# Relu values between the last tiles of an aggregation, and a narrower fifth node chunk, in a graph network with a mixture of experts

### What is the reference?

```python
def _gcn_conv(x, W, b, src, dst, norm, n):
    msgs = x[src] * norm[:, None]
    agg = jax.ops.segment_sum(msgs, dst, num_segments=n)
    return agg @ W + b
...
x = _gcn_conv(x_all, W1, b1, src, dst, norm, n)    # 1250 nodes, 512 -> 2048
z = jax.nn.relu(x)
z = _gcn_conv(z, W2, b2, src, dst, norm, n)        # 2048 -> 512
```

### What does the change do?

The last four scaled tiles (numbers 8 to 11, 256 columns each) each get a place of their own in `agg_f`, which has room for two tiles of 512 columns. VectorE finishes tiles 0 to 7 before it scales the last four one after the other; then it finishes two of these, makes the relu's `z_b` and `z_l` of the first chunk, and finishes the other two. TensorE waits for the scaled tiles before the first `layer_2`, and for the finished ones before the fifth chunk of `layer_1`. In the fifth chunk `layer_1`, the relu and what follows it take 226 columns (the nodes that are real) rather than 256; `layer_2` is as before.

```diff
+        def scaled_at(n):
+            if n < 2 * KT:
+                return agg_f[:, n % 2, :]
+            return agg_f[:, n % KT // 2, n % 2 * 256:n % 2 * 256 + NCH[2][1]]
+
+        nodes_in = lambda c: min(ZC, N - c * ZC)
...
             def scale(n):
-                m, lo, w = places[n]
+                m, lo, w, at_f = places[n]
                 v.wait_ge(agg_ps, n + 1)
                 if n >= 2:
-                    v.wait_ge(agg_done, n - 1)
...
+                    v.wait_ge(agg_done, n - 1 if n < 2 * KT else 2 * KT)
+                V.tensor_tensor(at_f, ps[:, n % 8, 0:w], dinv_row[:, lo:lo + w], ALU.mult).then_inc(agg_scaled, 1)
+
+            def finish(n):
+                m, lo, w, at_f = places[n]
+                v.wait_ge(agg_scaled, n + 1)
+                V.tensor_copy(agg_b[:, m, lo:lo + w], at_f)
+                v.wait_ge(agg_round, n + 1)
+                V.tensor_tensor(agg_l[:, m, lo:lo + w], at_f, agg_r[:, m, lo:lo + w].bitcast(F32),
+                                ALU.subtract).then_inc(agg_done, 1)
 
             scale(0)
-            for n, (m, lo, w) in enumerate(places):
-                if n + 1 < len(places):
+            for n in range(2 * KT):
+                if n + 1 < 2 * KT:
                     scale(n + 1)
...
+                finish(n)
+            for n in range(2 * KT, 3 * KT):
+                scale(n)
...
+            finish(2 * KT)
+            finish(2 * KT + 1)
+            hidden(0, 0)
+            finish(2 * KT + 2)
+            finish(2 * KT + 3)
             with v.Fori(0, HG - 1) as g:
-                hidden(g, 0)
                 for c in range(1, NZ):
                     hidden(g, c)
                     add_up(g, c - 1)
                 rest_w1(g + 1)
                 add_up(g, NZ - 1)
                 rest_w2(g + 1)
-            hidden(HG - 1, 0)
+                hidden(g + 1, 0)
...
             def layer_1(g, c):
-                nodes = slice(c * ZC, (c + 1) * ZC)
+                nodes = slice(c * ZC, c * ZC + nodes_in(c))
...
-                        T.matmul(ps[:, 4 + (c * HQ + h) % 4, 0:ZC], W1_r[:, k, cols], agg_r[:, k, nodes], start=k == 0, stop=False)
+                        T.matmul(ps[:, 4 + (c * HQ + h) % 4, 0:nodes_in(c)], W1_r[:, k, cols], agg_r[:, k, nodes], start=k == 0, stop=False)
...
                 for c in range(1, NZ):
+                    if c == NZ - 1:
+                        pe.wait_ge(agg_done, len(NCH) * KT)
                     layer_1(g, c)
                     if c == 1:
                         pe.wait_ge(w2_rest, g + 1)
-                        pe.wait_ge(agg_done, len(NCH) * KT)
+                        pe.wait_ge(agg_scaled, len(NCH) * KT)
                     layer_2(g, c - 1)
```

More of the change, by code:

```diff
@@ L656, in _ @@
                     act.wait_ge(agg_scaled, n + 1)
-                    s.activation(agg_r[:, m, lo:lo + w], agg_f[:, n % 2, 0:w], ACT.Copy).then_inc(agg_round, 1)
+                    s.activation(agg_r[:, m, lo:lo + w], scaled_at(n), ACT.Copy).then_inc(agg_round, 1)
                     n += 1
@@ L669, in hidden @@
                     act.wait_ge(z_ps, n + 2)
-                    s.activation(z_f[:, h, :], ps[:, 4 + (c * HQ + h) % 4, 0:ZC], ACT.Relu,
+                    w = nodes_in(c)
+                    s.activation(z_f[:, h, 0:w], ps[:, 4 + (c * HQ + h) % 4, 0:w], ACT.Relu,
                                  bias=b1_now[:, h:h + 1]).then_inc(z_relu, 1)
                     act.wait_ge(z_relu, n + 1)
-                    s.activation(z_r[:, c % 2, h, :], z_f[:, h, :], ACT.Copy).then_inc(z_round, 1)
+                    s.activation(z_r[:, c % 2, h, 0:w], z_f[:, h, 0:w], ACT.Copy).then_inc(z_round, 1)
             act.wait_ge(ld_small, 48)
@@ L986, in _ @@
             v.wait_ge(dinv_rows, 3)
-            places = [(m, lo, w) for lo, w in NCH for m in range(KT)]
+            places = [(m, lo, w, scaled_at(n)) for n, (m, lo, w) in enumerate((m, lo, w) for lo, w in NCH for m in range(KT))]
             def scale(n):
-                m, lo, w = places[n]
+                m, lo, w, at_f = places[n]
                 v.wait_ge(agg_ps, n + 1)
                 if n >= 2:
-                    v.wait_ge(agg_done, n - 1)
-                V.tensor_tensor(agg_f[:, n % 2, 0:w], ps[:, n % 8, 0:w], dinv_row[:, lo:lo + w],
-                                ALU.mult).then_inc(agg_scaled, 1)
+                    v.wait_ge(agg_done, n - 1 if n < 2 * KT else 2 * KT)
[7 more added lines that the diff above has]
+                                ALU.subtract).then_inc(agg_done, 1)
             scale(0)
-            for n, (m, lo, w) in enumerate(places):
-                if n + 1 < len(places):
+            for n in range(2 * KT):
+                if n + 1 < 2 * KT:
                     scale(n + 1)
[L1002 to L1006, removed]
+                finish(n)
+            for n in range(2 * KT, 3 * KT):
+                scale(n)
             def hidden(g, c):
@@ L1011, in hidden @@
                     v.wait_ge(z_relu, n + 1)
-                    V.tensor_copy(z_b[:, c % 2, h, :], z_f[:, h, :])
+                    w = nodes_in(c)
+                    V.tensor_copy(z_b[:, c % 2, h, 0:w], z_f[:, h, 0:w])
                     v.wait_ge(z_round, n + 1)
-                    V.tensor_tensor(z_l[:, c % 2, h, :], z_f[:, h, :], z_r[:, c % 2, h, :].bitcast(F32),
+                    V.tensor_tensor(z_l[:, c % 2, h, 0:w], z_f[:, h, 0:w], z_r[:, c % 2, h, 0:w].bitcast(F32),
                                     ALU.subtract).then_inc(z_done, 1)
@@ L1401, in layer_1 @@
                     for k in range(KT):
-                        T.matmul(ps[:, 4 + (c * HQ + h) % 4, 0:ZC], W1_r[:, k, cols], agg_r[:, k, nodes], start=k == 0, stop=False)
+                        T.matmul(ps[:, 4 + (c * HQ + h) % 4, 0:nodes_in(c)], W1_r[:, k, cols], agg_r[:, k, nodes], start=k == 0, stop=False)
                     for k in range(KT):
                         for w, a in ((W1_b, agg_l), (W1_l, agg_b)):
-                            last = T.matmul(ps[:, 4 + (c * HQ + h) % 4, 0:ZC], w[:, k, cols], a[:, k, nodes],
+                            last = T.matmul(ps[:, 4 + (c * HQ + h) % 4, 0:nodes_in(c)], w[:, k, cols], a[:, k, nodes],
                                             start=False, stop=k == KT - 1 and w is W1_l)
```

### What did one profiled run look like?

The page is one execution under the profiler, slowest core; times in us unless marked ns, Lnnn a source line. Parts: engine busy times, 40 slices in busy tenths (PEclk is TensorE's granted clock), DMA queues, the critical chain, the costliest instruction groups (busy, mean ns, idle before and its releaser), DMA issues.

```text
span 870.6 us, 18874 instructions
## 1 busy us (share of the span) xinstructions
PE 807.1 (93%) x7264; PEld 717.4 (82%) x7305; DVE 616.7 (71%) x915; ACT 435.5 (50%) x623; POOL 267.1 (31%) x282
## 2 busy tenths in 40 slices
PE   1999989999999999996299999999999999999994
PEld 0668877877778777885299999999999999999994
DVE  7995475566655666698686677666867778878881
ACT  1743233444434444244265567566665666766761
POOL 4010020000000000463124363545546466455553
PEclk9999999999999999997589999999999999999998
DMA  4000200111001100734399687879788798889821
GB/s 142 1 2 9 89 1 1 48 48 48 24 24 48 48 0 0 266 117 134 97 377 303 226 262 235 261 261 287 222 269 256 273 295 242 272 274 274 299 74 19
DMA packets 73552, 133.41 MB, mean 153 GB/s; under 512 B 8364, under 2 KB 12792, under 8 KB 73524
## 3 DMA queue, kind: packets, MB, share of 16 engines
q1 hardware_dynamic: 66980, 119.85, 41.1%
q0 software_dynamic: 6544, 13.18, 6.6%
HBM read 122.69 MB, written 12.54 MB: 155 GB/s over the span
## 4 chain that ended last, share of the span: by engine, by line
PE 41%; issue 18%; POOL 15%; DMA 12%; DVE 8%; ACT 2%; POOLq 1%; SPq 0%; DVEq 0%; ACTq 0%
DMA out<-rows_out,idx_put 12%; PE ps L1416 8%; PE ps L1405 7%; POOL held L520 6%; PE ps L1317 5%; PE ps L1402 4%; PE ps L1419 3%; POOL idx_now L528 3%; PE ps L1463 3%; PE ps L1365 2%; PE ps L1523 2%; POOL grow L532 2%; POOL grow L531 1%; POOL idx_put L545 1%; PE ps L1528 1%
## 5 line engine op out<-in xcount | busy, mean ns | idle before, releaser
L1115 DVE TENSOR_TENSOR w_l<-raw,w_r 128x2048 bf16<-128x2048 f32 x94 | 213.3, 2284 | 0.3 <-ACT w_r L687 0.3
L687 ACT ACTIVATE w_r<-raw 128x2048 fp32r<-128x2048 f32 x96 | 181.4, 1907 | 0.2 <-DMA raw<-in_L_ffn_w 0.2
L1528 PE MATMUL ps<-xT_l,w_r 128*128 128x0 bf16 x1024 | 155.9, 232 | 0.0
L1530 PE MATMUL ps<-xT_r,w_l 128*128 128x0 bf16 x1024 | 154.6, 233 | 0.0
L1523 PE MATMUL ps<-xT_r,w_r 128*128 128x224 f32 x1024 | 146.6, 286 | 2.6 <-issue 2.4
L1523 PEld LDWEIGHTS ps<-xT_r,w_r 128*128 128x128 f32 x1024 | 125.9, 194 | 3.4 <-issue 3.1
L1218 DVE TENSOR_TENSOR h_f<-ps,sil 128x448 f32<-128x448 f32 x64 | 39.9, 624 | 98.6 <-PE ps L1530 98.1
L1528 PEld LDWEIGHTS ps<-xT_l,w_r 128*128 128x128 bf16 x1024 | 96.8, 98 | 3.1
L481 POOL TENSOR_TENSOR pow_out<-pow_in,minus_half 128x8 f32<-128x8 f32 x10 | 20.6, 2056 | 253.0 <-DVE pow_in L1052 253.0
L1530 PEld LDWEIGHTS ps<-xT_r,w_l 128*128 128x128 bf16 x1024 | 97.7, 97 | 0.1
L520 POOL TENSOR_TENSOR held<-ones 128x1 f32<-128x1 f32 x64 | 63.2, 987 | 104.0 <-DVE rows_out L1240 101.4
(11 more groups left out here) (271 smaller groups left out, 1595.8 us busy)
## 6 DMA issues: line engine op xcount, KB each, us to landing
raw<-in_L_ffn_w SPq DMA_DIRECT2D x64, 1024.0 KB, 6.4
raw<-in_L_ffn_wo SPq DMA_DIRECT2D x32, 1024.0 KB, 7.0
raw<-in_L_gnn_W SPq DMA_DIRECT2D x16, 512.0 KB, 4.0
x_in<-in_x SPq DMA_DIRECT2D x1, 2304.0 KB
x_re<-in_x SPq DMA_DIRECT2D x9, 256.0 KB, 2.9
xn_rows<-xn SPq DMA_DIRECT2D x9, 256.0 KB, 2.0
out<-xt SPq DMA_DIRECT2D x9, 256.0 KB
grow<-xn_rows,idx_now POOLq DMA_INDIRECT x32, 6.4
```

The source lines that it names most:

```text
L687: s.activation(w_r[:, m, half, :], raw[piece][:, :], ACT.Copy).then_inc(rounded[piece], 1)
L1115: V.tensor_tensor(w_l[:, m, half, :], raw[piece][:, :], w_r[:, m, half, :].bitcast(F32), ALU.subtract).then_inc(rested[piece], 1)
L1528: T.matmul(into(j).shape_from_register(wide), w_top[:, mat, half, 2 * lo + 1:2 * (lo + P):2], xT_l[:, k, :].shape_from_register(wide), sta ...
L1530: last = T.matmul(into(j).shape_from_register(wide), w_l[:, mat, half, lo:lo + P], xT_top[:, k, 1:2 * SLOTS:2].shape_from_register(every_o ...
```

### How long did it take before?

| What | Value |
|---|---|
| Time, median of 3 runs | 873.73 us (870.88 to 873.83) |
| The profiled execution: its time, its span | 873.29 us, 870.6 us |
| TensorE busy in the span | 807.1 us (93%) |
| Seven groups of the dense layers, 155 to 337 us: TensorE busy | 25.8 of each 26 us, granted clock 1.00 |
| Start of the dense layers, 118 to 130 us: TensorE busy | 8.01 of 12 us, granted clock 0.93 |
| From 130 to 155 us: TensorE busy | 24.75 of 25 us, granted clock 0.97 |
| One cast and one subtraction of a 256-column tile on VectorE | 0.28 and 0.42 us, started 0.20 us apart |

### What happened to the run time?

Change in run time: -0.69%.

| | Before | After |
|---|---|---|
| Time, median | 872.70 us (870.88 to 873.83, 4 runs) | 866.71 us (865.53 to 867.91, 4 runs) |
| Ratio, 95% interval | | 0.9931 (0.9916 to 0.9947) |
| The profiled execution: time, span | 873.29, 870.6 us | 867.91, 866.0 us |

A forecast was written before the change was run, and what follows sets the result against it. The prediction took TensorE to bound the dense layers away from their first microseconds. It summed 2.8 (waits at the start), 0.7 (clock) and 1.6 (fifth chunk) to 5.1 us less, forecasting 868.7 us, range 866.5 to 871.3.

The forecast's parts named there:

- The wait of 0.92 us before W1 ends: Start of the dense layers: W1 follows the aggregation at once, near 118.4, without TensorE's 0.92 us wait.
- The hold stays, the wait before W2 shrinks from 2.94 to 1.3 us, W2 starts 2.8 us sooner: Before the first W2 matmul: GpSimd's fill still holds VectorE's first cast; W2 starts near 125.2 instead of 128.03, 2.8 us less.
- A shorter wait may spare the half-speed W2 matmuls; half of 1.5 us counted: First W2 matmuls after the wait: a shorter wait may spare their half speed; 0.7 us counted of 1.5 us lost.
- The fifth chunk: 0.10 us in each bf16 series, 1.6 us in all; nothing from the f32 matmuls: Fifth chunk of all eight groups: 30 columns fewer save 0.10 us in each of 16 bf16 series, 1.6 us; f32 nothing.
- All of it on TensorE's path: Dense layers: the whole 5.1 us lies on TensorE's path, and the later stages only move forward.
- The rival, f32 matmuls at half rate below 256 columns (876 us): Fifth chunk: 64 f32 matmuls at 0.12 us more would add 7.6 us, 876 us in all; slower given 0.03.

The follow-up runs named there:

- order alone: The changed kernel with the fifth chunk at its full 256 columns, against the kernel before: 868.21 us, ratio 0.9950.
- width alone: The kernel before with the fifth chunk at 226 columns and nothing else changed: 871.32 us, ratio 0.9987.

### Why was the prediction right, and where it was not?

The forecast was 868.7 us (866.5 to 871.3), 5.1 us less than the 873.73 us known then (the sum itself gives 868.6); measured were 866.71 us, 6.0 us less than the 872.70 us of the kernel before. About half of the 2.0 us between forecast and result lies between these two times of the kernel before, the other half in terms that came out larger.

Main cause of the outcome: counted from the scaling of the ninth tile, TensorE's first W2 matmul comes 2.9 us sooner. GpSimd's fill of `yacc` (4.37 us) holds one bf16 cast of VectorE until the fill is over (3.45 us before, 3.93 us after, 0.28 us for other casts of this size). Before, two of the last four scalings, and ScalarE's relu that waits for them, stood behind this hold; now all four scalings come ahead of it and the relu runs during it. With the new order alone the kernel took 868.21 us, 4.1 us less than before (3.1 to 5.5), in runs side by side. The narrow fifth chunk is the smaller part: 1.85 us in the traces, and 1.0 us (0.2 to 2.1) in the time of the run with the width alone.

"Dense layers" means here the stretch from the ninth tile's scaling to the first matmul of the second aggregation, 6.32 us shorter in the trace of the changed kernel.

- **The wait of 0.92 us before W1 ends.** Right. The first W1 matmul came 1.60 us after the start of the ninth tile's scaling before (119.39 - 117.79), and comes 0.52 us after it now, right behind the aggregation's last matmul.
- **The hold stays, the wait before W2 shrinks from 2.94 to 1.3 us, W2 starts 2.8 us sooner.** Right: the cast was held for 3.93 us, the wait is 1.22 us, and from the same mark W2 starts 7.34 us later instead of 10.24, 2.9 us sooner. That the hold is what made the wait was only argued; the kernel before with the fill put off until the first chunk's `z_l` is made shows it: its cast took 0.28 us, the wait was gone, and the time was 868.11 us, 4.2 us less. The Trainium skill, page "SBUF — State Buffer", section "SBUF: two separate sides", says that VectorE and GpSimd share a pair of ports that one of them locks for a whole instruction, and that a VectorE operation with two SBUF inputs meets the lock only against a GpSimd operation that reads SBUF. The traces agree: the held casts last to 0.15 us after the fill's end wherever the fill is put, while with the fill put off a subtraction of two tiles in SBUF that began 0.27 us after the fill, which reads nothing, took its usual 0.43 us.
- **A shorter wait may spare the half-speed W2 matmuls; half of 1.5 us counted.** The stretch was sized well: from the first W2 matmul to the third chunk's W1 it took 4.59 us before and takes 3.01 us now, 1.58 us less, with the granted clock at 0.63 and 1.00. Between the two traces the change spares all of it, not half. What failed is the use of one trace for the old wait: with the width alone the wait was 2.94 us again and the first four W2 matmuls took 1.19 us, not 1.84. Two waits were made in the changed kernel with a needless addition of VectorE: behind 2.92 us the clock stayed up in the trace (869.31 us in all), behind 4.99 us it was half again (four in 2.07 us; 872.84 us in all). In the medians the term is what is left of 6.0 us beside 4.7 us of order and width, 1.3 us, which the interval of 4.6 to 7.3 us doesn't tell from nothing; with the order alone 1.3 us (0.3 to 2.6) is left of 4.1 us beside the order's 2.88 us of the traces. How often the old wait brings the fall stays open, so that the half was a guess, and its coming near the result is in part luck. The Trainium skill, page "TensorE: Matmul & The Clock Gate", section "What's actually happening", says that the same kernel measures different numbers of matmuls at the lower clock from run to run. The traces agree: from 66 to 74 us, where no run changes anything, the granted clock is 1.00 in two of the eight and 0.79 in six.
- **The fifth chunk: 0.10 us in each bf16 series, 1.6 us in all; nothing from the f32 matmuls.** Right for bf16, 0.79 against 0.89 us. Mis-sized for f32: four took 0.44 to 0.45 us instead of 0.47, so that a group of the dense layers is 0.23 us shorter (27.14 against 27.37 us), 1.85 us over eight. The prediction read eight f32 matmuls at 224 columns in 1.13 us as no sign of a gain, with nothing at 256 columns beside it. Beside four at 256 columns (0.71 us in the same view, and 0.47 us for each four more) eight would take 1.18 us, an estimate from these rows, so that the row did hold a small gain.
- **All of it on TensorE's path.** Right for the dense layers: 2.88 us of order, 1.58 us of clock and 1.85 us of width, each read from rows of its own, make up the 6.32 us by which they are shorter. The later stages did move forward, but the two spans differ by 4.6 us only: 1.19 us went ahead of the dense layers, where nothing is changed and the granted clock was 0.79 instead of 1.00 (66 to 74 us), and half a microsecond in the later stages, which no run explains.
- **The rival, f32 matmuls at half rate below 256 columns (876 us).** It didn't come: 0.44 us for four at 226 columns.

### What carries over to other kernels?

When an engine's short instruction lasts many times its usual length and ends, wherever it is put, just behind the end of another engine's long one, suspect a hold: look for what can run before it, or put the long one where the engine that needs the result still has other work. Here the fill put off (4.2 us) and the work reordered around it (4.1 us) gave about the same. And a stretch at a lower clock in one trace is one draw: before it goes into a sum, look for a second trace with the same wait.

### What did the runs show of the hardware?

- A fill by GpSimd of 128 x 5120 f32 (4.37 us) stops a 256-column f32-to-bf16 cast of VectorE until it ends: 3.45, 3.93 and 3.78 us instead of 0.28, in three kernels. Scalings that read PSUM and SBUF ran beside it (four in 1.42 us, partly under the fill), and so did a subtraction of two SBUF tiles (0.43 us, as without the fill).
- f32 matmuls in series, each with its own weights, took 0.47 us for four at 256 columns and 0.44 to 0.45 us at 226, that is 0.118 and 0.111 us each: they shrink by about half as much as the bf16 ones, from 0.111 to 0.099 us.
- TensorE's clock fell to half behind a wait of 4.99 us in the one trace there is, behind waits of 2.92 to 2.94 us in one trace of three, and in none of four with a wait of 2.29 us or less.
